# Shared expert weights added in SBUF in the tail, one-hot rows turned by PE, and another order of the head's work

## The diff under test

The table `wsum` is gone. The tail loads the routed experts from the input `wr` (with a seventeenth of zeros), and `shared` adds the shared weights and the identity to four loaded experts at a time in SBUF. The transposed one-hot rows, which GpSimd made by comparison, are now transposes of `oh` on PE, copied by ScalarE. The head's work is in another order.

```diff
 def expert(eng, q, p, g, loaded):
-    eng.dma_start(we[:, p * GQ + g, :, :], wsum[ds(e, 1)]...)
+    eng.dma_start(we[:, p * GQ + g, :, :], wr[ds(e, 1)]...)
+def shared(eng, p, half):
+    w = we[:, p * GQ + half * (GQ // 2):p * GQ + (half + 1) * (GQ // 2)]
+    eng.tensor_tensor(w, w, si[:].unsqueeze(1).to_broadcast([HID, GQ // 2, NL, HID]), ALU.add
+                      ).then_inc(we_summed[p][half], 1)
 # SyncE
-sp.dma_start(wall, wr.rearrange("x i l j -> i x l j")).then_inc(s_wall, 16)
-sp.wait_ge(wall_summed, 4)
-sp.dma_start(wsum[0:NX].rearrange("x i l j -> i x l j"), wall).then_inc(wsum_stored, 16)
-sp.dma_start(wsum[NX], si[:]).then_inc(wsum_stored, 16)
-sp.wait_ge(wsum_stored, 32)
 # GpSimd: head
-for i in range(4):
-    pool.tensor_scalar(oht[:, cols], qrow[0:NSK, cols], con("iotap", NSK), None, ALU.is_equal)
-for i in range(4):
-    pool.tensor_tensor(w, w, si[:].unsqueeze(1).to_broadcast([HID, NX // 4, NL, HID]), ALU.add)
 # GpSimd: last two segments
+if (s, j) in ((NSEG - 2, 2), (NSEG - 2, 5), (NSEG - 1, 3)):
+    first = (s - NSEG + 2, j // 4 if s < NSEG - 1 else 0)
+    pool.wait_ge(we_first[first[0]], 16 * GQ)
+    shared(pool, *first)
 # GpSimd: tail
     for p in range(2):
         pool.wait_ge(q_l1, 2 * qq + p + 1)
         experts(pool, 2 * qq + p + 2, p, 1)
+        pool.wait_ge(we_loaded[p][0], 16 * (GQ // 2) * (qq + 1))
+        shared(pool, p, 0)
+        if p == 0:
+            pool.wait_ge(we_loaded[p][1], 16 * (GQ // 2) * (qq + 1))
+            shared(pool, p, 1)
 # ScalarE
+def one_hot(j):
+    act.wait_ge(turned, j + 1)
+    act.activation(oht[:, j * T // 4:(j + 1) * T // 4], ps[0:NSK, turn_bank[j], :].bitcast(BF16), ACT.Copy)
+act.activation(gwh[:, 0, :], ps[0:FR, 0, 0:GC], ACT.Copy).then_inc(g_half, 1)
+act.activation(gwh[:, 1, :], gwr[:], ACT.Copy).then_inc(g_half, 1)
 # VectorE: head; the counts' comparisons `same` of the second half now come before the split of the counts,
 # the two casts of gwh go to ScalarE, and in_parts(0, 5) and si come behind the copies of the turned parts
-dve.tensor_copy(gwh[:, 0, :], gp).then_inc(g_step, 1)
-dve.tensor_copy(gwh[:, 1, :], gwr[:]).then_inc(g_step, 1)
 in_parts(1, 1)
-in_parts(0, 5)
 for c0 in range(4):
     dve.tensor_copy(f36n[:, c0 * 1024:(c0 + 1) * 1024], ps[0:FR, c0, :].bitcast(BF16))
+in_parts(0, 5)
+dve.tensor_tensor(si[:], si[:], con("ident").unsqueeze(1).to_broadcast([HID, NL, HID]), ALU.add)
 # VectorE: last segment, and at the end of each round of the tail
+if s == NSEG - 1 and n == 8:
+    dve.wait_ge(we_first[1], 16 * GQ)
+    shared(dve, 1, 1)
     result(qq)
+    dve.wait_ge(we_loaded[1][1], 16 * (GQ // 2) * (qq + 1))
+    shared(dve, 1, 1)
 # PE
+def turn(j):
+    for i in range(8):
+        m = pe.transpose(ps[0:NSK, turn_bank[j], :].bitcast(BF16)[:, i * 128:(i + 1) * 128],
+                         oh[:, c, b, :], cbn("ident"))
+    m.then_inc(turned, 1)
+for i in range(Q):
+    project(0, i)
+raw_t(0); project(1, 0); project(1, 1); raw_t(1); project(1, 2); project(1, 3); raw_t(2)
+dt(0); project(1, 4); project(1, 5); raw_t(3); dt(1); c_rows(0); project(1, 6); project(1, 7)
 def layer(l, qq, p):
-    if qq == 0:
-        pe.wait_ge(we_first[p], 16 * GQ)
-    else:
-        for half in range(2):
-            pe.wait_ge(we_loaded[p][half], 16 * (GQ // 2) * qq)
+    for half in range(2):
+        pe.wait_ge(we_summed[p][half], qq + 1)
-dt(0)
 b_t(0)
-c_rows(0)
-dt(1)
 du_t(0)
 burst(0, 0)
```

More of the change, by code:

```diff
@@ L95, in bass_lm_tower @@
 def bass_lm_tower(nc, tok, tokrow, consts, constb, chan, tokm, projt, wint, convt, xbt, xct, xdt, dtw, alog, wout, wit,
-                  ws, wo, wr, brb, route, routeb, wsum, crow, out):
+                  ws, wo, wr, brb, route, routeb, crow, out):
     with ExitStack() as ctx:
@@ L191, in bass_lm_tower @@
         prs = big[0:NSK, 12864:12928].rearrange("p (v b c) -> p v b c", v=2, b=B)
-        wall = big[:, 19456:23552].rearrange("p (x l j) -> p x l j", x=NX, l=NL)
         parts = big[:, 10448:11600].bitcast(BF16).rearrange("p (v c i j f) -> p v c i j f", v=2, c=NC, i=3, j=3)
@@ L214, in bass_lm_tower @@
         s_iota = sem("iota_loaded")
-        s_cb, s_si, s_wall, wall_summed, wsum_stored = (sem(n) for n in (
-            "constb_loaded", "shared_loaded", "experts_in", "experts_summed", "experts_stored"))
+        s_cb, s_si = sem("constb_loaded"), sem("shared_loaded")
         neg_a, exp_a = sem("neg_a"), sem("exp_a")
@@ L220, in bass_lm_tower @@
             "proj_centred", "setup1", "setup1_copied", "setup2", "setup2_copied", "setup3"))
-        g_step, bias_step, route_step, dsum_ready, dcen_ready, si_ready = (sem(n) for n in (
-            "g_step", "bias_step", "route_step", "dsum_ready", "dcen_ready", "si_ready"))
+        g_step, g_half, bias_step, route_step, dsum_ready, dcen_ready, si_ready = (sem(n) for n in (
+            "g_step", "g_half", "bias_step", "route_step", "dsum_ready", "dcen_ready", "si_ready"))
         pair_ready, gram_ready, gram_sb, wou_step = (sem(n) for n in (
             "pair_ready", "gram_ready", "gram_copied", "wou_step"))
-        tok_f, onehot, onehot_t, tri_ready, values, equal, before, split, looked = (sem(n) for n in (
-            "tok_float", "onehot", "onehot_t", "tri_ready", "values", "equal", "counts_before", "counts_split",
+        tok_f, onehot, onehot_t, turned, tri_ready, values, equal, before, split, looked = (sem(n) for n in (
+            "tok_float", "onehot", "onehot_t", "onehot_turned", "tri_ready", "values", "equal", "counts_before", "counts_split",
             "looked_up"))
@@ L254, in bass_lm_tower @@
         we_first = [sem(f"experts_first{p}") for p in range(2)]
+        we_summed = [[sem(f"experts_summed{p}{half}") for half in range(2)] for p in range(2)]
         out_stored = sem("out_stored")
         W2, WDT = slice(0, FR), slice(FR, FR + K * DI)
+        turn_bank = (3, 4, 6, 0)
+        raw_banks = (1, 2, 0, 3)
         GX, GRAM = slice(WDT.stop, WDT.stop + FR), slice(WDT.stop + FR, WDT.stop + FR + NF * NF)
@@ L315, in expert @@
             e = eng.value_load(slot[0:1, ds(q * GQ + g, 1)], min_val=0, max_val=NX)
-            eng.dma_start(we[:, p * GQ + g, :, :], wsum[ds(e, 1)].rearrange("o i l j -> i (o l) j")
+            eng.dma_start(we[:, p * GQ + g, :, :], wr[ds(e, 1)].rearrange("o i l j -> i (o l) j")
                           ).then_inc(loaded, 16)
@@ L357, in _ @@
                 sp.dma_start(dst[:], src).then_inc(s_late, 16)
-            sp.dma_start(wall, wr.rearrange("x i l j -> i x l j")).then_inc(s_wall, 16)
-            sp.wait_ge(si_ready, 1)
-            sp.wait_ge(wall_summed, 4)
-            sp.dma_start(wsum[0:NX].rearrange("x i l j -> i x l j"), wall).then_inc(wsum_stored, 16)
-            sp.dma_start(wsum[NX], si[:]).then_inc(wsum_stored, 16)
-            sp.wait_ge(route_step, 5)
-            sp.wait_ge(wsum_stored, 32)
             for s in range(NSEG):
@@ L379, in _ @@
                     if NSEG // 2 <= s < NSEG // 2 + 2 * GQ // CB_:
+                        opt_ge(sp, route_step, 5, blk == NSEG // 2 * CB_)
                         e = blk - NSEG // 2 * CB_
@@ L398, in _ @@
         def _(pool):
-            pool.wait_ge(s_iota, 16)
-            for i in range(4):
[L401 to L408, removed]
-            for i in range(4):
-                w = wall[:, i * NX // 4:(i + 1) * NX // 4]
-                pool.tensor_tensor(w, w, si[:].unsqueeze(1).to_broadcast([HID, NX // 4, NL, HID]), ALU.add
-                                   ).then_inc(wall_summed, 1)
             def gained(s):
@@ L436, in _ @@
                         gained(s + 2)
+                    if (s, j) in ((NSEG - 2, 2), (NSEG - 2, 5), (NSEG - 1, 3)):
+                        first = (s - NSEG + 2, j // 4 if s < NSEG - 1 else 0)
+                        pool.wait_ge(si_ready, 1)
+                        pool.wait_ge(we_first[first[0]], 16 * GQ)
+                        shared(pool, *first)
             pool.wait_ge(route_step, 5)
-            pool.wait_ge(wsum_stored, 32)
             with pool.Fori(0, Q // 2 - 1) as qq:
@@ L453, in _ @@
             act.preload_act_table_set("natural_log_exp_and_others")
+            def one_hot(j):
+                act.wait_ge(turned, j + 1)
+                act.activation(oht[:, j * T // 4:(j + 1) * T // 4], ps[0:NSK, turn_bank[j], :].bitcast(BF16), ACT.Copy
+                               ).then_inc(onehot_t, 1)
+            for j in range(3):
+                one_hot(j)
             act.wait_ge(set1, 1)
@@ L457, in _ @@
             act.activation(wdt[:], ps[:, 7, WDT].rearrange("p (k d) -> p k d", k=K), ACT.Copy).then_inc(set1_sb, 1)
+            one_hot(3)
             act.wait_ge(set2, 1)
@@ L464, in _ @@
             act.activation(na[:], na[:], ACT.Copy, scale=-1.0).then_inc(neg_a, 1)
+            act.wait_ge(set3, 1)
+            act.activation(gwh[:, 0, :], ps[0:FR, 0, 0:GC], ACT.Copy).then_inc(g_half, 1)
             act.wait_ge(ss_ready, 4)
@@ L469, in _ @@
```

(120 more changed lines are left out.)

## The computation

```python
h = tok(x)                      # attempts and correct answers so far, per skill -> 3 features -> 64
h = h + attn(layernorm(h))      # u, z = silu(...); delta = softplus(...)
                                # state = exp(delta * A) * state + delta * u * B; y = state . C
h = h + ffn(layernorm(h))
# ffn, two layers l, for the rows of a group with expert e:
#   f = relu(f @ Ws[l].T + bs[l] + f @ Wr[l, e].T + br[l, e] + f)
```

## Where the time went without the edit

| | |
|---|---|
| profiled execution | 528.33 us, span 526.7 us |
| PE busy | 469.7 us (89%) |
| VectorE busy | 432.3 us (82%) |
| ScalarE busy | 390.1 us (74%) |
| GpSimd busy | 353.2 us (67%) |
| granted TensorE clock, mean | 0.987 |

### Profiler output for the unedited kernel

How to read it: one execution, slowest core, us unless ns; L and a number is a source line. 1 busy time by engine, 2 the same in 40 slices (tenths; PEclk the granted TensorE clock), 3 DMA queues, 4 the chain that set the end, 5 groups by cost and what they waited for, 6 DMA issues and landing times.

```text
span 526.7 us, 7159 instructions
## 1 busy us (share of the span) xinstructions
PE 469.7 (89%) x2354; PEld 237.0 (45%) x2354; DVE 432.3 (82%) x493; ACT 390.1 (74%) x711; POOL 353.2 (67%) x180
## 2 busy tenths in 40 slices
PE   3558879999989899999999998999999889999996
PEld 2334344444445445444444354444445333456555
DVE  6897668989999999989999999999999999422321
ACT  2036578888897989889897879898897987555651
POOL 4433057787878888887888878888878987331230
PEclk9999959999999999999999999999999999999999
DMA  8404603354544464454555465745544542043451
GB/s 273 134 0 169 240 21 151 159 174 174 210 174 161 161 239 159 171 179 189 201 192 180 186 206 178 250 170 189 199 172 168 217 176 80 0 123 94 146 151 49
DMA packets 24146, 85.08 MB, mean 162 GB/s; under 512 B 3630, under 2 KB 13999, under 8 KB 15663
## 3 DMA queue, kind: packets, MB, share of 16 engines
q1 hardware_dynamic: 22082, 81.24, 43.1%
q0 software_dynamic: 1152, 3.15, 2.3%
q10 hardware_dynamic: 876, 0.24, 0.2%
HBM read 80.82 MB, written 3.80 MB: 161 GB/s over the span
## 4 chain that ended last, share of the span: by engine, by line
PE 35%; ACT 28%; DVE 23%; issue 8%; DMA 2%; POOL 2%; ACTq 1%; POOLq 1%; DVEq 0%
DVE big L904 13%; PE ps L1158 12%; ACT big L508 11%; ACT ps L525 10%; PE ps L1137 5%; PE ps L1230 5%; DVE bd L880 4%; PE ps L1118 3%; ACT dut L498 2%; PE ps L1090 2%; PE ps L1104 2%; ACT xe L485 2%; DMA ch<-chan 1%; ACT xe L483 1%; POOL big L428 1%
## 5 line engine op out<-in xcount | busy, mean ns | idle before, releaser
L428 POOL TENSOR_TENSOR big<-big 128x1024 f32<-128x1024 f32 x128 | 300.8, 2363 | 57.4 <-DVE big L904 55.1
L904 DVE TENSOR_TENSOR_SCAN big<-ps,carry,big 128x512 f32<-128x512 f32 x192 | 236.9, 1269 | 10.3 <-ACT ps L525 9.3
L1158 PE MATMUL ps<-big,cf 128*128 128x512 f32 x512 | 240.7, 603 | 1.2 <-POOL big L428 1.2
L525 ACT ACTIVATE ps<-dl,na 128x512 f32<-128x512 f32 x256 | 176.7, 697 | 24.4 <-DVE big L904 23.4
L508 ACT ACTIVATE big<-ps 128x512 f32<-128x512 f32 x252 | 135.3, 592 | 21.5 <-PE ps L1137 21.5
L1158 PEld LDWEIGHTS ps<-big,cf 128*128 128x128 f32 x512 | 91.7, 190 | 109.9 <-issue 100.2
L1137 PE MATMUL ps<-bd,dut 32*128 32x256 f32 x1024 | 77.1, 417 | 23.7 <-ACT big L508 21.9
L1137 PEld LDWEIGHTS ps<-bd,dut 32*128 32x128 f32 x1024 | 48.3, 192 | 75.4 <-ACT big L508 45.7
L904 DVE TENSOR_TENSOR_SCAN big<-ps,big 128x512 f32<-128x512 f32 x64 | 75.9, 1213 | 7.1 <-ACT ps L525 6.8
L880 DVE TENSOR_TENSOR bd<-ps,cf 128x512 f32<-128x512 f32 x64 | 42.7, 669 | 4.6 <-PE ps L1137 2.6
L316 POOL DMA_DIRECT2D wes<-wsum x24 | 13.1, 546 | 45.1 <-issue 43.7
(11 more groups left out here) (172 smaller groups left out, 360.5 us busy)
## 6 DMA issues: line engine op xcount, KB each, us to landing
big<-crow SPq DMA_DIRECT2D x64, 1024.0 KB, 4.7
wes<-wsum SPq DMA_DIRECT2D x40, 128.0 KB, 3.0
wes<-wsum POOLq DMA_DIRECT2D x24, 128.0 KB, 2.8
big<-tokrow SPq DMA_DIRECT2D x2, 1024.0 KB, 6.3
big<-wr SPq DMA_DIRECT2D x1, 2048.0 KB, 11.4
wsum<-big SPq DMA_DIRECT2D x1, 2048.0 KB, 7.6
h_t<-z SPq DMA_DIRECT2D x8, 128.0 KB, 2.8
crow<-cst SPq DMA_DIRECT2D x8, 64.0 KB, 4.6
```

The costliest lines, as they stand in the source:

```text
L428: pool.tensor_tensor(pv[:, at % NPV], hb[:, s % 2, 2 * j:2 * j + 2, :], cr[:, blk % NCR, n:n + 2, :], ALU.mult).then_inc(p_done, 1)
L525: act.activation(ps[:, AB + st % NA, :], dl[:, s % 3, :], ACT.Exp, scale=na[:, k * N + n:k * N + n + 1]).then_inc(a_ready, 1)
L904: dve.tensor_tensor_scan(h, way(ps[:, AB + st % NA, :]), h, initial, ALU.mult, ALU.add).then_inc(scan_done, 1)
L1158: pe.matmul(ps[:, YB, :], con("cen128"), pv[:, at % NPV, w, :], start=False, stop=stop).then_inc(sum_done, 1)
```

## Expected

It took VectorE's nearly unbroken chain to bound the head and nearly critical expert loads the tail. 526.7 - 9 (head) + 19 (tail) + 2 (adds in the last segments) = 538.7, shaded to 538 us; range 528 to 545.

## On the chip

New time over old: 1.054, so slower.

The changed kernel took 556.0 us (median of four, 549.31 to 556.27) against 526.57 before: a ratio of 1.054, with a 95% interval of 1.050 to 1.057. The profiled execution has a span of 554.6 us and a mean granted TensorE clock of 0.929, where it was 0.987. The prediction was 538 us, and its range of 528 to 545 did not hold the time. The execution profiled for the kernel before was the slowest of its four (528.3 us), so up to some 2 us between its trace and the others, in the head, may be that.

The account below looks back on a forecast made before the run.

Parts of the forecast that it names:

- the sum of 538.7: Whole kernel: 526.7 less 9 for the head, plus 19 for the tail and 2 for four adds; shaded to 538 us.
- The second tile's weights come late, because GpSimd adds before it issues: Tail: GpSimd waits for the first tile's loads (1.5 us), adds twice (4.7 us), and only then issues the second tile's.
- 7.5 us of delay each, 19 us together: Tail: loads and adds 7.5 us later per round; 5.7 in each of two rounds, 7.5 in the last, 19 together.
- the slack of 1.8: Tail: PE allowed 15.1 us for the expert loads and the last pair needed 13.3, leaving 1.8 us.
- The head gains 9 us: Head: VectorE's shorter chain gains 9 us, not 14, as ScalarE's activations wait again because of PE's order.
- Four adds in the last two segments cost 2 us: Last two scan segments: three adds on GpSimd and one on VectorE cost about 2 us.
- The way in which it might end faster, 519 us: Head starts 14 us earlier, shorter clock wait helps, half the tail's delay hides under PE's work; chance of faster 0.12.

## Looking back

### Why the prediction was wrong

The main cause: the adds in the three rounds of the tail, in which the next pair's experts are loaded, make PE wait some 7 us for weights, and PE, having stood idle, then does its work at the 1.2 GHz level of its clock, which costs some 17 us more. With these adds left out the kernel took 529.6 us instead of 556.0. With the adds kept and PE given idle work in the waits it took 542.06.

Of the some 17 us by which the sum of 538.7 fell short, 8.6 are the head, 7.4 the tail's adds (26.4 against 19) and 1.7 the adds ahead of the tail, by the differences of the measured times.

- **"The second tile's weights come late, because GpSimd adds before it issues."** Right in kind. In the first round PE got to the second tile 18.4 us after layer 1 of the first tile of the pair before, where, in a round that waits for loads alone, it is 13.3. With all adds on VectorE and GpSimd only issuing, the first two rounds took 18.95 and 19.43 us, about as before the change (18.9 and 19.0).
- **"7.5 us of delay each, 19 us together."** Too much. The waits added 3.3 us in the first round and 4.1 in the last, 7.4 together. The delay in the first round was 5.1 us and not 7.5, and the slack of 1.8 held. GpSimd's four issues after the adds took 2.14 us, where four took 4.3 in the kernel before (467.29 to 471.56): it had read the addresses while the adds ran. In the second round there was no wait, because PE was slow by then and came later than the weights; with idle work in the waits, and so at the full clock, the three rounds were 3.0, 2.6 and 4.8 us longer.
- **The step that failed** is that a late tile was priced as a wait alone, with PE's work after it at the old price. The granted clock fell to 0.51 for the 24 us after the first wait and to 0.58 after the last, 16 expert matmuls took 3.31 us and not 1.73, and the two stretches behind the waits grew by 10.7 and 6.5 us. That the tail's term of 19 came within 7.4 us of the measured 26.4 is luck: waits that were too long by 11.6 stood in for 17.2 of slow clock that were not in it. The Trainium skill, "TensorE: Matmul & The Clock Gate", section "Part 1: The HAM clock gate", says that the throttled clock is the default and activity is what lifts it; the trace agrees as to the fall, 1.00 before the idle 3.30 us and 0.51 after, and not as to the rise, since 24.00 us of busy PE went by at 0.51. The prediction named PE's clock only as something that might help in the head.
- **"The head gains 9 us."** Mis-sized. With all adds left out, so that only the head was new, the kernel took 525.93 us, 0.4 less than before (ratio 0.9967 to 0.9999; its ten times spread from 523.59 to 526.99). VectorE did its part: the copies began 6.3 us earlier, and the cast of the biases fell from 2.42 to 0.28 us with GpSimd's adds gone. The last z activations (ScalarE's SiLU of z) ended only 1.1 us earlier, because ScalarE waited 2.85 and 3.81 us for projections that PE now did after two delta projections of about 2 us each. The prediction had taken off 5 us for this order; that it took most of the gain is read from the trace, and no run took it alone. How much is left goes with PE's speed in the head, which differs between kernels with the same head: where the second delta projection took 1.12 us, z ended at 45.43 and the first scans that take a carried state began at 93.0 us; where it took 2.07, at 48.50 and 95.7. Why PE reached full speed earlier in one execution than in another stays open.
- **"Four adds in the last two segments cost 2 us."** Mis-sized: 3.7 us by the measured times (529.60 without the round adds, 525.93 without these too), and 5.6 or more by the traces, in which the stretch from the first scans that take a carried state to the tail is 359.1 us with no adds and 364.8 to 366.6 with these. The two engines met there: VectorE's add took 2.18 us beside GpSimd's products and add, and not 1.22.
- **The way in which it might end faster, 519 us**, counted on half of the delay hiding under PE's other work. PE had no such work between the two tiles of a pair, where it stood idle for 3.30 and 3.53 us, and idling cost more than its length. Nor did the head start 14 us earlier.

### What to carry to other kernels

Price a new wait on PE twice: its length, and the work behind it at the slow clock until the clock comes back; here the second was more than double the first. Work between a load's landing and its use belongs where the consumer has slack, and not in the queue that issues the next loads: with the adds moved from there to VectorE the kernel took 543.38 us instead of 556.0. A step that is done once for 16 experts in an idle stretch is not made cheaper by doing it for each of 64 loaded groups in the stretch that ends last.

### What the hardware showed that was not expected

The clock did not come back while PE was busy for all of 24.00 us at 0.51, and in the next stretch it was at 1.00; what released it no run shows.

A granted clock of 1.00 in the rows does not by itself mean fast matmuls. In the kernel before (window, length, busy time and number of PE, its weight loads, VectorE, ScalarE and GpSimd, then granted clock, DMA share, GB/s):

```profile
49.00:58.00 9.00, 8.30 (x18) 4.00 (x18) 4.84 (x8) 2.94 (x5) 0.00 (x0) 1.00 0.35 115
```

In that window a delta projection of two passes took 2.08 us (at 49.42), twice the 0.98 us of a variance matmul of the same width in the tail (four passes in 1.95 us at 492.14).

GpSimd's issues came 1.24 us apart in the kernel before (467.29, 468.51, 469.75 us), but four took 2.14 us together when they stood behind an add: the reading of the expert numbers ran while the adds did (the chain has it, on GpSimd's queue, from 476.44 to 479.59 us, and the adds ran from 475.46 to 480.12). The timeline of the changed kernel:

```profile
475.46 4.66 POOL L329 TENSOR_TENSOR wes<-wes,si 128x1024 f32<-128x1024 f32 x2 [1.66 <-DMA wes<-wr]
...
480.05 2.14 POOL L317 DMA_DIRECT2D wes<-wr  x4
```

VectorE's add and GpSimd's instructions slow each other when they overlap:

```profile
440.26 2.18 DVE L329 TENSOR_TENSOR wes<-wes,si 128x1024 f32<-128x1024 f32 x1
...
441.31 3.34 POOL L329 TENSOR_TENSOR wes<-wes,si 128x1024 f32<-128x1024 f32 x1
...
535.23 1.22 DVE L329 TENSOR_TENSOR wes<-wes,si 128x1024 f32<-128x1024 f32 x1 [5.36 <-DMA wes<-wr]
```

Alone, VectorE needed 1.22 us; beside a product of GpSimd's (to 441.36) and then its add 2.18, and GpSimd's add 3.34 where it takes about 2.36. The Trainium skill, "SBUF — State Buffer", section "Who interferes with whom", says that a VectorE instruction with two inputs in SBUF contends with a GpSimd instruction that reads SBUF. The trace agrees.
